# Cross-attention and feed-forward kernel: the feed-forward's first two norms made one, its second norm reordered

### What does this kernel compute?

```python
x = x + cross_attention(layernorm(x), ctx_1024, mask, Wq, Wkv, Wout, b_out)   # 16 heads of 64
x = x + ffn(layernorm(x), ...)

def layernorm(x, eps=1e-05):
    m = mean(x, axis=-1); v = var(x, axis=-1)
    return (x - m) / sqrt(v + eps)

def ffn(x, ln1_g, ln1_b, w1, b1, ln2_g, ln2_b, w2, b2):      # 256 -> 1024 -> 256
    h = layer_norm(x, ln1_g, ln1_b)           # a second norm, on rows that were just normalised
    h = h @ ternary_quant(w1).T + b1          # weights in {-1, 0, 1} times one scale
    h = gelu(h)                               # exact
    h = layer_norm(h, ln2_g, ln2_b)
    return h @ ternary_quant(w2).T + b2
```

### What was edited?

The two first norms become one: the variance of the rows normalised once is known from the variance v of the rows themselves, so both norms together are one subtraction and one product with (v (1 + eps) + eps squared) to the power -1/2. z, its statistics and its buffer go; hn is made from y directly and has four buffers. The second norm's mean is subtracted ahead of GpSimd's product, and its inverse standard deviation, with the scale of w2 folded in, is multiplied in at the output. The lags become shorter (gelu's statistics, gn and gm in iteration f itself, the transposes at f-2, second product and output at f-3), and the order of the operations within an iteration changes on every engine. The last output weights are split in slot 2 instead of 7, the feed's iterations go to other slots, and an activation on one column loads gelu's table at iteration -2. Iteration 1 has another slot on TensorE than on the other engines. Of the parts of `feed` mostly the new lines are shown (in the order GpSimd, TensorE, ScalarE, VectorE); the lines that they replace stand in the kernel before.

```diff
+WO_LAST_AT = 2
...
-Y_LEAD, Z_LEAD, HN_LEAD, H_LEAD, PARTS_LEAD, YB_LEAD = 5, 4, 3, 2, 1, 3
-STATS_LAG, NORM_LAG, TURN_LAG, DOWN_LAG, OUT_LAG = 1, 2, 3, 4, 5
+Y_LEAD, HN_LEAD, YB_LEAD, H_LEAD = 4, 3, 3, 2
+TURN_LAG, DOWN_LAG, OUT_LAG = 2, 3, 3
 STORE_LAG = 3
 PAIRS = B // 2
 
 
-FEED_AT = {(STEPS - 1, 11): -5, (STEPS - 1, 13): -4, (STEPS, 1): -3, (STEPS, 5): -2, (STEPS, 6): -1, (STEPS, 7): 0,
-           (STEPS, 8): 1, (STEPS, 12): 2, (STEPS + 1, 0): 3}
-FEED_LATER = range(4, TILES_ALL + OUT_LAG)
+FEED_AT = {(STEPS - 1, 8): -4, (STEPS - 1, 12): -3, (STEPS, 5): -2, (STEPS, 8): -1, (STEPS, 9): 0,
+           (STEPS, 10): 1, (STEPS + 1, 0): 2}
+FEED_BESIDE_AT = {**{at: f for at, f in FEED_AT.items() if f != 1}, (STEPS, 13): 1}
+FEED_LATER = range(3, TILES_ALL + OUT_LAG)
...
+                dve.tensor_tensor(weights.inv_sq[:], w_scale[:, 1:2], w_scale[:, 1:2], ALU.mult)
...
-                    sp.wait_ge(z_ready, QT * (b - 1))
+                    sp.wait_ge(hn_ready, QT * (b - 1))
...
             def feed(f):
-                if tile_ok(f, NORM_LAG):
-                    k = f - NORM_LAG + 1
-                    if k == 1:
+                if f == -Y_LEAD:
+                    pool.wait_ge(half2_set, 1)
+                    for kind, m in TILES_IN:
+                        pool.wait_ge(tile_split[kind, m], B)
+                    pool.tensor_scalar(b1_parts[:], mask_raw[:], 0.0, 0.0, ALU.mult, ALU.mult).then_inc(b1_zeroed, 1)
+                if tile_ok(f, 0):
+                    if f == 0:
                         pool.wait_ge(vec_in, 48)
...
+                    pool.wait_ge(gn_ready, f + 1)
+                    wait_for(pool, g_turned, f - 1)
+                    pool.tensor_tensor(gm[:, f % 2], gn[:, f % 2], g2_row[:], ALU.mult).then_inc(gm_ready, 1)
+                if tile_ok(f, -H_LEAD):
+                    x = f + H_LEAD
                     pool.wait_ge(h_hi, x + 1)
                     pool.tensor_tensor(ht_lo[:, x % 2], ht[:, x % 2], ht_hi[:, x % 2].bitcast(F32),
                                        ALU.subtract).then_inc(h_lo, 1)
+                if stats_ok(f):
+                    pool.wait_ge(vared, stats_done(f))
+                    pool.tensor_tensor(rstd[:, f % 4], var[:, f % 2], half2[:], ALU.pow).then_inc(rstded, 1)
...
-                    if s in WEIGHT_SPLITS and has_job(at, *WEIGHT_SPLITS[s][:2]):
+                    if step(at) == STEPS:
+                        if s == WO_LAST_AT:
+                            split_weights(at, "wo", -1, 0)
+                    elif s in WEIGHT_SPLITS and has_job(at, *WEIGHT_SPLITS[s][:2]):
...
-                    if (step(at), s) in FEED_AT:
-                        feed(FEED_AT[step(at), s])
+                    if (step(at), s) in FEED_BESIDE_AT:
+                        feed(FEED_BESIDE_AT[step(at), s])
...
 
             def feed(f):
+                if tile_ok(f, 0):
+                    if f == 0:
+                        pe.wait_ge(exped, STEPS * SLOTS)
+                        pe.wait_ge(b1_in, 16)
+                    wait_for(pe, gelued, f - 1)
+                    for h in range(HALVES):
+                        pe.matmul(f_ps[:, f % 2, h * 512:(h + 1) * 512], weights.two_ones[:],
+                                  b1_parts[:, h * 512:(h + 1) * 512], start=True, stop=False)
+                    pe.wait_ge(h_lo, f + 1)
+                    for c in range(DC):
+                        for part_of_h in (ht_hi, ht_lo):
+                            for h in range(HALVES):
+                                last = pe.matmul(f_ps[:, f % 2, h * 512:(h + 1) * 512], part_of_h[:, f % 2, c],
+                                                 t1[:, c, h * 512:(h + 1) * 512], start=False,
+                                                 stop=c == DC - 1 and part_of_h is ht_lo)
+                    last.then_inc(up, 1)
                 if tile_ok(f, TURN_LAG):
                     x = f - TURN_LAG
                     if x == 0:
                     pe.wait_ge(hn_ready, x + 1)
                     wait_for(pe, h_taken, x)
                     for c in range(DC):
-                        last = pe.transpose(h_ps[:, c * P:(c + 1) * P], hn[:, x % 2, c * P:(c + 1) * P], ident[:])
+                        last = pe.transpose(h_ps[:, c * P:(c + 1) * P], hn[:, x % 4, c * P:(c + 1) * P], ident[:])
                     last.then_inc(h_turned, 1)
...
 
             def feed(f):
...
+                if tile_ok(f, 0):
+                    if f == 0:
+                        units_are_over(act, "kv")
+                    wait_for(act, gn_ready, f - 1)
+                    act.wait_ge(up, f + 1)
+                    act.activation(act_out[:, f % 2], f_ps[:, f % 2], ACT.Gelu,
+                                   scale=weights.scale[:, 0:1]).then_inc(gelued, 1)
                 if tile_ok(f, -H_LEAD):
                     x = f + H_LEAD
                     if x == 0:
                         act.wait_ge(vec_in, 48)
+                        act.activation(neg_mean[:, 0:1], n1_sb[:, 0:1], ACT.Gelu)
                         units_are_over(act, "k")
                     act.wait_ge(h_turned, x + 1)
                     wait_for(act, h_lo, x - 1)
                         last = act.activation(ht[:, x % 2, c], h_ps[:, c * P:(c + 1) * P], ACT.Identity,
                                               bias=n1_sb[:, c:c + 1], scale=g1_sb[:, c:c + 1])
                     last.then_inc(h_taken, 1)
+                if tile_ok(f, TURN_LAG):
+                    x = f - TURN_LAG
+                    act.wait_ge(g_turned, x + 1)
+                    wait_for(act, down, x - 1)
+                    act.activation(gt_hi[:, x % 2], g_ps, ACT.Copy).then_inc(g_hi, 1)
                 if tile_ok(f, 0):
...
+                    act.wait_ge(negated, f + 1)
+                    wait_for(act, gm_ready, f - 1)
+                    act.activation(gn[:, f % 2], act_out[:, f % 2], ACT.Identity, bias=neg_mean[:, f % 2:f % 2 + 1],
+                                   scale=1.0).then_inc(gn_ready, 1)
...
-            def normalize(dst, rows, f, kind):
-                q = (f - 1) % 2
-                return dve.tensor_scalar(dst, rows, mv[:, q, kind, 0:1], rstd[:, q, kind:kind + 1],
-                                         ALU.subtract, ALU.mult)
+                    if (step(at), s) in FEED_BESIDE_AT:
+                        feed(FEED_BESIDE_AT[step(at), s])
 
             def feed(f):
                 q = f % 2
                 if f == -Y_LEAD:
                     dve.memset(mv[:], 1.0).then_inc(mv_set, 1)
                     dve.wait_ge(mv_set, 1)
...
                 if stats_ok(f):
                     if tile_ok(f, -Y_LEAD):
                         x = f + Y_LEAD
                         v = x // QT % 2
                         dve.wait_ge(y_in_s[v], 16 * (x // TILES + 1))
                         last = dve.bn_stats(y_stats[:, q], y_in[:, v, x % QT])
...
+                    if tile_ok(f, 0):
+                        dve.wait_ge(gelued, f + 1)
                         for h in range(2):
-                            last = dve.bn_stats(g_stats[:, q, h], act_out[:, (f - STATS_LAG) % 2, h * 512:(h + 1) * 512])
+                            last = dve.bn_stats(g_stats[:, q, h], act_out[:, f % 2, h * 512:(h + 1) * 512])
                     last.then_inc(stat, 1)
                     dve.wait_ge(stat, stats_done(f))
-                    if tile_ok(f, STATS_LAG):
+                    if tile_ok(f, 0):
                         last = dve.bn_aggr(mv[:, q, 0], g_stats[:, q])
                     if tile_ok(f, -Y_LEAD):
                         last = dve.bn_aggr(mv[:, q, 1], y_stats[:, q])
-                    if tile_ok(f, -Z_LEAD):
-                        last = dve.bn_aggr(mv[:, q, 2], z_stats[:, q])
                     last.then_inc(aggr, 1)
                     dve.wait_ge(aggr, stats_done(f))
-                    dve.tensor_scalar(var[:, q], mv[:, q, :, 1], EPS, None, ALU.add).then_inc(vared, 1)
+                    wait_for(dve, rstded, stats_done(f - 2))
+                    if tile_ok(f, 0):
+                        wait_for(dve, gn_ready, f - 1)
+                        dve.tensor_scalar(neg_mean[:, q:q + 1], mv[:, q, 0, 0:1], -1.0, None, ALU.mult).then_inc(negated, 1)
+                    dve.tensor_scalar(var[:, q, 0:1], mv[:, q, 0, 1:2], EPS, weights.inv_sq[:, 0:1], ALU.add, ALU.mult)
+                    dve.tensor_scalar(var[:, q, 1:2], mv[:, q, 1, 1:2], 1.0 + EPS, EPS * EPS, ALU.mult,
+                                      ALU.add).then_inc(vared, 1)
+                if tile_ok(f, -HN_LEAD):
+                    x = f + HN_LEAD
+                    if x == 0:
+                        units_are_over(dve, "q")
+                    dve.wait_ge(rstded, stats_done(f - 1))
+                    wait_for(dve, h_turned, x - 3)
+                    dve.tensor_scalar(hn[:, x % 4], y_in[:, x // QT % 2, x % QT], mv[:, (f - 1) % 2, 1, 0:1],
```

(74 more changed lines are left out.)

9 lines of the change are left out of this document (1 added, 8 removed).

### What did one profiled run look like?

One profiled execution on the slowest core, in us unless ns is written; L12 is line 12 of the kernel. 1 busy time (PEld: TensorE's weight loads), 2 busy tenths in 40 slices (PEclk: granted clock), 3 DMA queues, 4 the chain that ended last, 5 costly groups with the idle time before them and its releaser, 6 DMA issues.

```text
span 1959.4 us, 58847 instructions
## 1 busy us (share of the span) xinstructions
PE 1880.4 (96%) x23772; PEld 1422.9 (73%) x23772; DVE 1436.9 (73%) x2946; ACT 1412.8 (72%) x2495; POOL 1524.1 (78%) x1403
## 2 busy tenths in 40 slices
PE   2899999999999999999999999999999999977998
PEld 2777777777777777777777777777777777746887
DVE  4567777777777767777777777777668767777997
ACT  2677877787777777777777777777778777745775
POOL 1677888778877887788778877787789887656886
PEclk8899999999999999999999999999999999998999
DMA  5532434233333434332433332343434332201111
GB/s 159 129 71 67 118 85 105 70 95 88 98 85 98 107 80 112 86 95 74 107 85 100 86 102 68 91 107 89 102 98 107 80 94 69 72 7 38 52 43 33
DMA packets 151592, 168.85 MB, mean 86 GB/s; under 512 B 77814, under 2 KB 100598, under 8 KB 151068
## 3 DMA queue, kind: packets, MB, share of 16 engines
q1 hardware_dynamic: 151276, 164.97, 33.0%
q0 software_dynamic: 48, 0.13, 0.1%
HBM read 63.33 MB, written 17.83 MB: 41 GB/s over the span
## 4 chain that ended last, share of the span: by engine, by line
PE 85%; DVE 10%; issue 1%; POOL 1%; DMA 1%; ACT 1%; POOLq 0%; SPq 0%; DVEq 0%
PE m_ps L786 28%; PE m_ps L856 23%; PE s_ps L840 18%; PE t_ps L824 14%; DVE g_stats L1232 2%; DVE gt_lo L1247 1%; PE s_ps L841 1%; DVE z L1184 1%; DVE out_sb L1201 1%; DVE f_var L1243 1%; PE m_ps L915 1%; DVE s_ps L1145 1%; DVE y_stats L1225 0%; DVE hn L1184 0%; DVE gbias L1252 0%
## 5 line engine op out<-in xcount | busy, mean ns | idle before, releaser
L747 POOL TENSOR_SCALAR probs<-probs,rinv 128x1024 f32<-128x1024 f32 x512 | 597.5, 1167 | 303.5 <-DVE rinv L1152 299.0
L1145 DVE CUSTOM_DVE_ANT_0 s_ps<-s_ps,mask_bias 128x1024 f32<-128x1024 f32 x512 | 630.4, 1231 | 147.6 <-PE s_ps L841 133.9
L1046 ACT ACTIVATE probs<-s_ps,low 128x1024 f32<-128x1024 f32 x512 | 568.9, 1111 | 1.0 <-DVE low L1145 1.0
L856 PE MATMUL m_ps<-pt,v_sb 128*64 128x512 f32 x2048 | 471.1, 602 | 0.0
L840 PE MATMUL s_ps<-k_hi,q_both 64*128 64x512 f32 x1024 | 443.2, 433 | 4.6 <-POOL k_lo L752 2.8
L841 PE MATMUL s_ps<-k_hi,q_both 64*128 64x512 f32 x1024 | 443.3, 433 | 0.0
L1114 DVE COPY pt<-t_ps 128x512 f32<-128x512 f32 x512 | 350.2, 684 | 104.1 <-PE t_ps L824 98.0
L824 PEld LDWEIGHTS t_ps<-ident,probs 64*128 64x128 f32 x8192 | 311.4, 138 | 114.7 <-issue 109.3
L824 PE MATMUL t_ps<-ident,probs 64*128 64x64 f32 x8192 | 344.1, 223 | 8.8 <-DVE pt L1114 5.5
L1017 ACT ACTIVATE pt<-t_ps 128x512 f32<-128x512 f32 x512 | 305.9, 598 | 59.1 <-PE m_ps L856 43.6
L856 PEld LDWEIGHTS m_ps<-pt,v_sb 128*64 128x64 f32 x2048 | 136.7, 137 | 261.9 <-issue 261.5
(11 more groups left out here) (141 smaller groups left out, 3911.9 us busy)
## 6 DMA issues: line engine op xcount, KB each, us to landing
q_both<-q_both SPq DMA_DIRECT2D x128, 256.0 KB, 3.7
wq_both<-wq_both SPq DMA_DIRECT2D x64, 256.0 KB, 4.8
wk_both<-wk_both SPq DMA_DIRECT2D x128, 128.0 KB, 3.1
wv_both<-wv_both SPq DMA_DIRECT2D x64, 256.0 KB, 4.2
raw_w<-in_wq SPq DMA_DIRECT2D x32, 256.0 KB, 4.9
raw_w<-in_wk SPq DMA_DIRECT2D x32, 256.0 KB, 4.4
raw_in<-in_ctxT SPq DMA_DIRECT2D x32, 256.0 KB, 4.5
raw_w<-in_wv SPq DMA_DIRECT2D x32, 256.0 KB, 3.5
```

Source lines behind the costliest of these rows:

```text
L747: pool.tensor_scalar(tile, tile, rinv[:, t:t + 1], 1.0, ALU.mult, ALU.mult).then_inc(normed, 1)
L856: last = pe.matmul(out, now[:, g, 2 * j + r], chunk, start=j == 0, stop=j == QT - 1)
L1046: act.activation(probs[:, t % (2 * QT)], s_ps[:, t % 2], ACT.Exp, bias=low[:, t:t + 1], scale=-1.0, accum_out=rowsum[:, t:t + 1]).then_inc ...
L1145: dve.tensor_tensor_reduce(out=tile, in0=tile, in1=bias, scale=1.0, scalar=LARGEST, op0=ALU.add, op1=ALU.min, accum_out=low[:, s:s + 1]).t ...
```

### How long did it take before?

| | |
|---|---|
| median of 3 runs | 1966.58 us (1959.11 to 1966.76) |
| the profiled execution | 1961.16 us, span 1959.4 us |
| TensorE (PE) busy | 1880.4 us, 96% of the span |
| VectorE (DVE) busy | 1436.9 us, 73% |
| ScalarE (ACT) busy | 1412.8 us, 72% |
| GpSimd (POOL) busy | 1524.1 us, 78% |
| from the first gelu to the last | 1757.9 to 1938.7 us |
| 1850 to 1900 us: PE, DVE, ACT, POOL busy | 50.00, 49.38, 36.72, 42.90 us |

### What was expected?

TensorE's own matmuls and transposes were taken to set the feed-forward pace, with the gain at the ends. 1 + 10 + 3 + 1 = 15 us took 1966.58 to about 1951, leaned to 1949 us; range 1938 to 1959.

### What happened to the run time?

New time over old: 0.9883, so faster.

The changed kernel takes 1940.76 us (median of 4 runs, 1940.31 to 1941.3); the kernel before took 1964.51 us beside it (4 runs, 1959.11 to 1966.76). The ratio is 0.9883, 95% interval 0.986 to 0.9906: 23.75 us faster. The two profiled executions, whose traces are compared from here on, differ by less (spans 1959.4 and 1938.7 us), since the kernel before was profiled at 1961.16 us, one of its quicker executions. In 32 later executions beside the experiments its medians were 1960.39 to 1961.61 us, so that some 20 us (an estimate from these) is the fairer size of the gain.

What follows compares the result with a forecast made beforehand.

Steps and rivals of the forecast that it cites:

- TensorE sets the steady pace: Feed-forward loop: TensorE's matmuls and transposes, all kept, space the gelus; 0 to 3 us won over some 28 tiles, say 1.
- The barrier of the last attention output: Fill: last output's store and read-back before the third batch of rows come sooner; 10 us booked of 12.
- the last weights' sooner split: Fill: splitting the last output weights sooner, with the last values ahead of more feed, brings the barrier forward about 7 us.
- the values' place: Fill: last values split ahead of more of the feed; with the weights' sooner split, barrier about 7 us forward.
- a smaller lead: Fill: one row less of lead lets one more tile (5.45 us) run ahead of the barrier.
- the table load: Fill: loading the table sooner is worth about 1 us.
- The tail: End of kernel: power (0.85 us) and 1.59 us behind it no longer precede the last product; 2 to 4 us, say 3.
- the step on the power: Feed-forward loop: the power leaves gn's path; its leaving was counted at the end, within 2 to 4 us, say 3.
- The rival: Every tile: TensorE waits for GpSimd's product, remainder, power and sum, 0.8 us times 28; near 1974 us; chance of slower 0.05.

### Why was the prediction right, and where its steps missed?

The prediction said 1949 us, 17.6 us below the 1966.58 that it started from, with a range of 1938 to 1959; the kernel takes 1940.76 us. Direction and range were right, the size was short: the terms add up to 15 us, and 23.75 were measured beside a kernel before at 1964.51 us, 20.7 between the two profiles. That the range held is in part luck, for the reasons given for the steady stretch and the tail were not borne out, and of those for the fill only a part.

**The main cause.** The feed-forward fills sooner: from the last attention transpose to the gelu of tile 8 (the fill) it takes 54.4 us instead of 67.9, 13.5 of the 20.7 us between the two profiles; 3.0 us come from the steady stretch behind it (to the gelu of tile 31), 2.8 from the tail behind that. It takes both halves of the change. With the new norms, lags and order of operations but the old slots the kernel took 1946.66 us (ratio 0.9923, interval 0.9901 to 0.9945, 13.7 us less than before), with 61.3 us of fill. With the new slots and the sooner split of the weights alone, and both norms and their lags kept, it took 1965.91 us, 5.5 us more than before. So the new form of the iterations carries the larger part, and the slots add 6.9 us to the fill only on top of it. Norms, lags and order were not tried apart; what speaks of them is that work put back on VectorE cost the fill 1.3 us and the power put back ahead of gn cost it 4.9. Some 1.9 us of the 13.5 (an estimate from the two pairs that follow) are TensorE's clock: before, it was 0.66 on average from 1770 to 1780 us, after TensorE had stood still for 3.8 us, and 24 products took 2.71 us and, behind another wait of 5.1 us, eight transposes 1.94; in the changed kernel it stayed at 1.00 there, and they took 1.65 and 1.06.

**TensorE sets the steady pace: true of the changed kernel, not of the kernel before.** The step put 0 to 3 us on this stretch and booked 1, since the gap between gelus stayed at 5.45 us when VectorE lost its work on the y rows, and took VectorE and TensorE to be at their limit. It won 3.0, 0.13 us a tile (5.44 to 5.31). The trace of the kernel before shows why the gap stayed: the ring of gbias on VectorE, gn on ScalarE and product, power and remainder on GpSimd closed in 5.45 us with no gap above 0.11 us, and VectorE's statistics, the y rows' among them, were ready just when the product ended (1857.73 and 1857.69 us), so that less of them could not shorten it. It kept that pace to the last tiles (the product at 1926.11, 1931.55 and 1936.97), and went round in 4.97 us where no remainder ran beside gbias any more, which then took 0.14 us instead of 0.61. TensorE lost some 0.1 us a tile behind VectorE's remainder. In the changed kernel the power no longer stands ahead of gn, and TensorE's own work paces the loop at 5.31 us; with the new slots alone, and the old iterations, the stretch stayed at 124.9 us (125.06 before, 122.02 after). This is read from the traces; that a power ahead of gn closes such a ring is shown by the run told further down. VectorE was not at its limit: its record says 49.38 of 50 us, but gbias's 0.61 us are mostly time beside GpSimd's remainder. With about 0.78 us of work a tile (an estimate; the record grew by 4.47 us in 50) put back on VectorE in the changed kernel for nothing, the gap became 5.39 us: VectorE counts a little, by how late its remainder frees the transposes' buffer. The Trainium skill, in "Perfetto Trace Analysis", section "Identifying the Most-Contended Engine", warns that matmul busy time is not a good measure of headroom on TensorE. The traces agree: the record says 50.00 of 50 us before and after, and yet the pace changed.

**The barrier of the last attention output: the step that failed in its reason.** The prediction booked 10 us for the fill and 1 for the table load, since the last weights' sooner split and the values' place would bring the store of the last output forward by 7 us and a smaller lead would let one more tile run ahead. The fill won 13.5. The store came 5.6 us sooner (23.5 instead of 29.1 us after the last transpose), but not through the weights: with their split put back to its old slot alone, store and fill stayed within 0.1 us. GpSimd had idle time for it in either slot; with the split in slot 2 it then waited 8.0 us for ht_hi anyway. And with the old slots 6.6 us of the fill were won although the store left at 28.4 us, about as late as before. There the other reason, the smaller lead, held: VectorE no longer waited for the load behind the store (5.2 us before), as it asks for the third batch one iteration later. Gelu's table (1.28 us) is now loaded at 1745.38, right behind the last copy of the attention, and off the chain; its share of the fill was not separated from the rest.

**What the slots bring: the order of jobs in two queues, and more.** Put in the old slots, the new iteration 0 has GpSimd make product, remainder, power and sum ahead of the last values' split, and TensorE waited 8.2 us. Moving GpSimd's iterations 0 and 1 alone behind the split did not shorten the fill (61.3 us): the wait passed to VectorE's addition, 4.7 us. With that addition ahead of iteration 1 as well the fill was 57.7 us, half of the way. The rest stays open; by the chain it is GpSimd's iteration -1 and the weights' split ahead of the last values, and TensorE's clock, 0.83 on average from 1760 to 1770 us there and 1.00 in the changed kernel, may have a share. The Trainium skill says in "Perfetto Trace Analysis", section "Sequencer Loop", that an engine's instructions go into a queue and wait there for their semaphores; the trace agrees, GpSimd stood 1.35 us before a product while the values' split behind it held TensorE.

**The tail: right in size, its reason not borne out.** 3 us were booked because the power and 1.59 us behind it left the way to the last product; the tail won 2.8. But with the power put back ahead of gn the tail stayed at 17.8 us. What ends last there now is two rounds of transposes, copy and remainder; the lags, one or two iterations shorter, are what remains of the reasons, not tried alone.

**What the step on the power overlooked.** With the power at the head of GpSimd's iteration and gn made to wait for it, and nothing else undone, the kernel took 1957.23 us, with 5.85 us a tile. A ring of gn on ScalarE and product, remainder, sum and power on GpSimd then closes in 5.87 us, longer than TensorE's 5.31; the statistics had been ready 0.9 us before the power began, which stood behind GpSimd's work of the iteration before. The prediction counted the power's leave at the end only; in the new order it is what keeps the steady pace with TensorE and is worth 12.5 us there, and 4.9 us in the fill.

**The rival** (TensorE waiting for GpSimd at every tile, 1974 us) did not come: between 1800 and 1900 us the waits hold no TensorE matmul waiting for GpSimd, and GpSimd itself waits 17.0 us for gn. It was near: with the power ahead of gn GpSimd does pace the loop.

### What carries over to other kernels?

Where a stage is paced by one engine, work taken off its neighbours shows at the ends: count the fill and the drain by the orders in each engine's queue, and look there for a wait that stands ahead of somebody else's job. A new schedule belongs to the lags that it was made for: nearly the same slots cost 5.5 us with the old lags and won 6.9 us of the fill with the new. Before a pace is put down to an engine whose record is full, look for a ring across queues: follow one tile's operations until they come back to the same one (here norm, product, power, and the next norm), and compare the time around with the leading engine's own work.

### What was not expected of the hardware?

VectorE's record counts as busy some time in which an operation of GpSimd runs beside it. In the kernel before, a 128x3 operation of VectorE took 0.20 us in full tiles and up to 1.92 us in the last ones, each time ending 0.03 us behind GpSimd's product. The last such row of its chain:

```profile
1937.48 1.92 DVE f_var L1243
```

It ends at 1939.40, and the product, 2.40 us from 1936.97, at 1939.37. So VectorE reads 4.93 us of 5 from 1935 to 1940 us, just as from 1900 to 1905, although its y-row work had ended in between. What makes it wait there was not tried.

VectorE, 90% busy (45.45 of 50 us) when unread work was added to it in the changed kernel and without a place of its own on the chain, still cost 0.08 us a tile through a seam of 0.1 us between its remainder and TensorE's transposes. With the new norms in the old slots TensorE stood still for 8.2 us, from 1759.8 to 1768.0 us. Its granted clock was 1.00 up to 1760 us, 0.50 (the lower of the two levels, 1.2 GHz) from 1762 to 1770 and 1.00 again from 1772. Pairs of 64x256 products behind the wait started every 0.21 us at the lower level and every 0.12 us at the higher.
